# Store waits moved across stage barriers, and one kept identity, in a two-layer decoder kernel

**Trace summary.** How to read it: one execution, slowest core, us unless ns; L and a number is a source line. 1 busy time by engine, 2 the same in 40 slices (tenths; PEclk the granted TensorE clock), 3 DMA queues, 4 the chain that set the end, 5 groups by cost and what they waited for, 6 DMA issues and landing times. The chain is left out here.

```text
span 2881.1 us, 48674 instructions
## 1 busy us (share of the span) xinstructions
PE 2610.5 (91%) x17291; PEld 2102.2 (73%) x17291; DVE 1696.8 (59%) x3807; ACT 1291.3 (45%) x3417; POOL 859.3 (30%) x868
## 2 busy tenths in 40 slices
PE   6999986799998899998999999999999983698895
PEld 4666754699997688886888888888888873455552
DVE  6767787834344666665766666666666657222221
ACT  4777775322223444443655555555555541111221
POOL 3344312000001555553322222222222220344443
PEclk9999998899999999999999999999999995899997
DMA  3110022300012555557512421421231118999976
GB/s 139 42 49 20 20 71 63 101 30 16 30 38 97 177 192 191 187 179 238 159 45 89 143 63 56 142 64 49 87 116 45 38 55 279 257 285 290 296 172 113
DMA packets 227279, 340.07 MB, mean 118 GB/s; under 512 B 24800, under 2 KB 111200, under 8 KB 226528
## 3 DMA queue, kind: packets, MB, share of 16 engines
q1 hardware_dynamic: 209728, 293.56, 32.3%
q0 software_dynamic: 14912, 39.85, 6.7%
q10 hardware_dynamic: 2400, 3.55, 0.4%
HBM read 230.56 MB, written 110.53 MB: 118 GB/s over the span
## 5 line engine op out<-in xcount | busy, mean ns | idle before, releaser
L2057 POOL TENSOR_SCALAR a_prob<-a_prob,a_rinv 128x640 f32<-128x640 f32 (+3 forms) x256 | 253.3, 989 | 750.9 <-DVE a_rinv L2218 750.9
L2208 DVE TENSOR_REDUCE a_mx<-a_s_ps 128x1 f32<-128x640 f32 (+3 forms) x256 | 262.2, 1024 | 251.7 <-PE a_s_ps L2128 245.6
L2081 ACT ACTIVATE a_probT<-a_t_ps 128x512 fp32r<-128x512 f32 (+3 forms) x512 | 237.3, 516 | 349.8 <-PE a_t_ps L2136 349.7
L2224 DVE TENSOR_TENSOR a_probT<-a_t_ps,a_probT 128x512 fp32r<-128x512 f32 (+3 forms) x512 | 276.6, 582 | 44.7 <-ACT a_probT L2081 44.4
L2072 ACT ACTIVATE a_prob<-a_s_ps,a_nb,a_rs 128x640 f32<-128x640 f32 (+3 forms) x256 | 268.0, 1047 | 13.3 <-DVE a_nb L2209 13.3
L137 PE MATMUL a_o_ps<-a_probT,a_v 128*128 128x256 f32 x832 | 246.4, 296 | 0.0
L138 PE MATMUL a_o_ps<-a_probT,a_v 128*128 128x256 f32 x832 | 233.9, 281 | 0.0
L139 PE MATMUL a_o_ps<-a_probT,a_v 128*128 128x256 f32 x832 | 233.8, 281 | 0.0
L2136 PE MATMUL a_t_ps<-h_ident,a_prob 128*128 128x128 f32 x1664 | 225.1, 274 | 2.2 <-POOL a_prob L2057 2.1
L2136 PEld LDWEIGHTS a_t_ps<-h_ident,a_prob 128*128 128x128 f32 x1664 | 194.4, 141 | 25.0 <-POOL a_prob L2057 2.5
L736 PEld LDWEIGHTS a_bank<-a_ident,a_prob 128*128 128x128 f32 x1024 | 112.2, 143 | 123.0 <-ACT a_prob L580 96.4
(11 more groups left out here) (326 smaller groups left out, 7115.9 us busy)
## 6 DMA issues: line engine op xcount, KB each, us to landing
m_ring<-in_w_gate SPq DMA_DIRECT2D x64, 384.0 KB
m_ring<-in_w_up SPq DMA_DIRECT2D x64, 384.0 KB
m_ring<-in_w_down SPq DMA_DIRECT2D x64, 384.0 KB
l_q_hi<-p_turned SPq DMA_DIRECT2D x64, 256.0 KB, 2.4
l_q_lo<-p_turned SPq DMA_DIRECT2D x64, 256.0 KB, 2.1
h_split<-l_q_hi SPq DMA_DIRECT2D x62, 256.0 KB, 3.1
h_split<-l_q_lo SPq DMA_DIRECT2D x62, 256.0 KB, 3.8
l_v_hi<-p_vs SPq DMA_DIRECT2D x32, 256.0 KB, 2.3
```

The source lines that it names most:

```text
L2057: pool.tensor_scalar(prob[:, k % 4, 0:w], prob[:, k % 4, 0:w], rinv[:, k % 4:k % 4 + 1], 1.0, ALU.mult, ALU.mult).then_inc(s["weighted"], 1)
L2081: act.activation(probT[0][:, pair % 2, i * 4:i * 4 + n, k % 2], t_ps[i][:, 0:n * P].rearrange("p (m n) -> p m n", n=P), ACT.Copy).then_inc ...
L2208: step(dve.tensor_reduce(mx[:, k % 4:k % 4 + 1], s_ps[:, k % 2, 0:w], AX.X, ALU.max))
L2224: dve.tensor_tensor(probT[1][:, pair % 2, i * 4:i * 4 + n, k % 2], t_ps[i][:, 0:n * P].rearrange("p (m n) -> p m n", n=P), probT[0][:, pai ...
```

**Starting point.**

| what | value |
|---|---|
| time, median of 3 runs | 2875.52 us (2870.35 to 2885.74) |
| the profiled execution's own time | 2882.89 us |
| its span in the profile | 2881.1 us |
| TensorE matmul busy | 2610.5 us (91%) |
| TensorE weight load busy | 2102.2 us (73%) |
| VectorE busy | 1696.8 us (59%) |
| ScalarE busy | 1291.3 us (45%) |
| GpSimd busy | 859.3 us (30%) |

**Computes.**

```python
x = x + tanh(g_xattn[0]) * L0_xattn(layernorm(x), ctx, mask, ...)  # int8-style q and o projections, 16 heads
x = x + tanh(g_ffn[0])   * L0_ffn(layernorm(x), ...)               # fp4 weights, silu, RMS of the result
x = x + tanh(g_xattn[1]) * L1_xattn(layernorm(x), ctx, ...)        # 16 heads, 4 kv heads, rotary, context + own keys
x = x + tanh(g_ffn[1])   * L1_ffn(layernorm(x), ...)               # 64 experts, top 8, capacity 128
```

**Change tried.** The waits for the last stores leave the ends of the first four stages. They are put into the next stage: before the loads that read those rows (the third load of rows, the last batch of rows, the loop over queries), and before the first instruction that writes memory of the stage before from which a store may still be reading. Two buffers change places in their stages' memory for that. The identity and the exponent are made once, in the first stage, and kept to the end. In the routing stage the reciprocal root and the shift are made in four parts of four columns, each before the batch that uses it.

```diff
 def layer0_attention(nc, d, x_out, h, kept):
-        c = constants(st, nc)
+        c = {**kept, "ones": sb("ones", [P, P], F32)}
...
-                for i in range(3):
+                for i in range(1, 3):
                     sp.wait_ge(stored[i], 16 * NT * len(range(i, B, 3)))
...
+        return stored[(B - 1) % 3], 16 * NT * len(range((B - 1) % 3, B, 3))
 def layer0_ffn(nc, d, x_in, x_out, h, early, rows_stored, c):
...
                 def load_x(u):
+                    if u == 2:
+                        sp.wait_ge(*rows_stored)
...
-                for u in range(2):
-                    sp.wait_ge(stored[u], 16 * (UNITS // 2))
...
-                make_constants(pool, c, consts_made)
...
                 for n in range(EARLY0, PIECES0):
+                    if n == EARLY0 + 3:
+                        act.wait_ge(*rows_stored)
...
-                pe.wait_ge(consts_made, CONSTS)
 def layer1_projections(nc, d, x_in, scr, early, h, rows_stored):
...
+                    if g == 2:
+                        for sem_of_rows in rows_stored:
+                            sp.wait_ge(sem_of_rows, 16 * (UNITS // 2))
...
-                for slot in range(RING_T):
-                    sp.wait_ge(t_stored[slot], 32 * len(range(slot, ITEMS, RING_T)))
                 for u in range(2):
-                    sp.wait_ge(v_stored[u], 32 * TILES)
                     sp.wait_ge(r_stored[u], 16 * (TILES // 2))
...
-                pool.memset(c["ident"][:], 0.0).then_inc(s["consts_made"], 1)
-                pool.memset(c["mhalf"][:], -0.5).then_inc(s["consts_made"], 1)
-                pool.wait_ge(s["consts_made"], 2)
-                pool.affine_select(out=c["ident"][:], ...)
-                pool.tensor_copy(c["identb"][:], c["ident"][:]).then_inc(s["consts_made"], 1)
...
+                            if n_v == 0:
+                                for sem_of_rows in rows_stored:
+                                    act.wait_ge(sem_of_rows, 16 * (UNITS // 2))
...
-                pe.wait_ge(s["consts_made"], 3)
 def layer1_attention(nc, d, x_in, scr, x_out, early, moments, heads_stored):
+        def wait_stored(eng, tiles):
+            for slot in range(RING_T):
+                eng.wait_ge(t_stored[slot], 32 * (tiles * TURNED // RING_T))
+            for u in range(2):
+                eng.wait_ge(v_stored[u], 32 * tiles)
...
+                wait_stored(sp, NT)
                 load_v(0, 0)
...
                 load_rows(sp, early, scr, x_src, 1)
+                wait_stored(sp, TILES)
                 for quad in range(TILES * 4):
...
-                for u in range(2):
-                    sp.wait_ge(x_stored[u], 16 * (TILES // 2))
                 sp.wait_ge(s["zero_stored"], 16 * (OUT_ROWS // P))
...
                 exp(0)
                 exp(1)
+                wait_stored(act, TILES)
 def route(nc, d, x_in, table, out, slots, ring, load, moments, rows_stored, c):
...
                 for b in ORDER:
+                    if b == B - 1:
+                        for u in range(2):
+                            sp.wait_ge(rows_stored[u], 16 * (TILES // 2))
...
-                pool.tensor_tensor(rstd[:], ve[:], mhalf16[:], ALU.pow).then_inc(s["rstd_ready"], 1)
-                make_constants(pool, c, s["consts_made"])
+                for b in ORDER:
+                    pool.tensor_tensor(rstd[:, b * NT:b * NT + NT], ve[:, b * NT:b * NT + NT], mhalf16[:, 0:NT],
+                                       ALU.pow).then_inc(s["rstd_ready"], 1)
...
+                    dve.wait_ge(s["rstd_ready"], j + 1)
+                    dve.scalar_tensor_tensor(shift[:, at], moments[:, at, 0], -1.0, rstd[:, at], ALU.mult,
+                                             ALU.mult).then_inc(s["shifted"], 1)
 def experts(nc, table, out, second, slots, wgu, wd, w_loaded, load, c):
...
-                make_constants(pool, c, s["consts_made"])
...
-                pe.wait_ge(s["consts_made"], CONSTS)
```

More of the change, by code:

```diff
@@ L265, with layer0_attention @@
 PIECES_AT = GROUPS0 - 15
-def layer0_attention(nc, d, x_out, h):
+def layer0_attention(nc, d, x_out, h, kept):
     with ExitStack() as ctx:
@@ L1127, in first_ffn_weights, with layer0_ffn @@
             "left_shift": left_shift, "shift_bits": shift_bits, "mask_bits": mask_bits, "scale_bits": scale_bits, "make_whole": make_whole, "split_high": split_high, "split_low": split_low, "split": split}
-def layer0_ffn(nc, d, x_in, x_out, h, early):
+def layer0_ffn(nc, d, x_in, x_out, h, early, rows_stored, c):
     with ExitStack() as ctx:
@@ L1163, in layer0_ffn @@
         split_lo, down_lo = h["s"]["split_lo"], h["s"]["down_lo"]
-        (consts_made, gate_loaded, gated, x_ready, normed, x_turned, x_hi,
+        (gate_loaded, gated, x_ready, normed, x_turned, x_hi,
          x_lo, gu_done, tanhed, h_made, h_hi, h_lo, y_done, squared, var_ready, rstd_ready, ms_ready, rms_ready,
          y_used, step_dve) = (
-             sem(n) for n in "consts_made gate_loaded gated x_ready normed "
+             sem(n) for n in "gate_loaded gated x_ready normed "
              "x_turned x_hi x_lo gu_done tanhed h_made h_hi h_lo y_done squared var_ready rstd_ready ms_ready "
@@ L1428, in layer0_ffn @@
         st.clear()
+        return stored
 H1 = 16
@@ L1450, with attention_buffers @@
 SHARED_CH = 3
-def attention_buffers(st, nc):
+def attention_buffers(st, nc, c):
     sb, sem = st.sb, st.sem
-    c = {"ident": sb("ident", [P, P], F32), "identb": sb("identb", [P, P], BF16), "mhalf": sb("mhalf", [P, 1], F32)}
     split = [sb(f"split{i}", [P, SHARED_CH * KC * 512], F32R) for i in range(2)]
@@ L1528, in load_rows, with layer1_projections @@
     sp.dma_start(a["x"][:, u], x_src[tile]).then_inc(a["x_loaded"][u], 16)
-def layer1_projections(nc, d, x_in, scr, early, h):
+def layer1_projections(nc, d, x_in, scr, early, h, rows_stored):
     with ExitStack() as ctx:
@@ L1536, in layer1_projections @@
         c = early["c"]
+        vs = [sb(f"vs{i}", [P, 2, 512], F32R) for i in range(2)]
         own = [sb(f"w{i}", [P, CHUNKS - SHARED_CH, KC, 512], F32R) for i in range(2)]
@@ L1554, in layer1_projections @@
         turned = [sb(f"turned{i}", [P, RING_T, 512], F32R) for i in range(2)]
-        vs = [sb(f"vs{i}", [P, 2, 512], F32R) for i in range(2)]
         bank = [ps(f"bank{i}", [P, 512], F32) for i in range(8)]
@@ L1655, in _ @@
             def _(pool):
-                pool.memset(c["ident"][:], 0.0).then_inc(s["consts_made"], 1)
-                pool.memset(c["mhalf"][:], -0.5).then_inc(s["consts_made"], 1)
-                pool.wait_ge(s["consts_made"], 2)
-                pool.affine_select(out=c["ident"][:], in_=c["ident"][:], compare_op=ALU.not_equal, fill=1.0, base=0,
-                                   pattern=[[-1, P]], channel_multiplier=1).then_inc(s["consts_made"], 1)
-                pool.wait_ge(s["consts_made"], 3)
-                pool.tensor_copy(c["identb"][:], c["ident"][:]).then_inc(s["consts_made"], 1)
                 pool.memset(mhalf16[:], -0.5).then_inc(s["consts_made"], 1)
                 pool.memset(early["future"][:], 0.0).then_inc(s["consts_made"], 1)
-                pool.wait_ge(s["consts_made"], 6)
+                pool.wait_ge(s["consts_made"], 2)
                 pool.affine_select(out=early["future"][:], in_=early["future"][:], compare_op=ALU.is_ge, fill=BIG, base=0,
@@ L1934, in layer1_projections @@
         st.clear()
+        return t_stored, v_stored
 def layer1_scratch(nc):
@@ L1947, with layer1_attention @@
 ZERO_QUAD = 12
-def layer1_attention(nc, d, x_in, scr, x_out, early, moments):
+def layer1_attention(nc, d, x_in, scr, x_out, early, moments, heads_stored):
     with ExitStack() as ctx:
@@ L1965, in layer1_attention @@
         prob = sb("prob", [P, 4, M1], F32)
-        probT = [sb(f"probT{i}", [P, 2, M1 // P, 2, P], F32R) for i in range(2)]
         oT = [sb(f"oT{i}", [P, 2, 2, P], F32R) for i in range(2)]
         mx, nb, rsum, rinv = (sb(n, [P, 4], F32) for n in ("mx", "nb", "rsum", "rinv"))
+        probT = [sb(f"probT{i}", [P, 2, M1 // P, 2, P], F32R) for i in range(2)]
         s_ps = ps("s_ps", [P, 2, M1], F32)
@@ L1981, in layer1_attention @@
         x_dst = x_out[0:T].rearrange("(g p) d -> g p d", p=P)
+        t_stored, v_stored = heads_stored
+        def wait_stored(eng, tiles):
[3 more added lines that the diff above has]
+                eng.wait_ge(v_stored[u], 32 * tiles)
         def blocks(k):
@@ L2270, in layer1_attention @@
         st.clear()
+        return x_stored
 E = 64
@@ L2284, with route @@
 HALF = T // 2
-def route(nc, d, x_in, table, out, slots, ring, load, moments):
+def route(nc, d, x_in, table, out, slots, ring, load, moments, rows_stored, c):
     with ExitStack() as ctx:
@@ L2346, in _ @@
                 prefetch(0, 2)
-                sp.wait_ge(s["consts_made"], CONSTS + 2)
+                sp.wait_ge(s["consts_made"], 1)
                 sp.dma_start(table[T:], zeros[:]).then_inc(s["zero_stored"], 16)
@@ L2362, in _ @@
```

(40 more changed lines are left out.)

**Estimate beforehand.** TensorE was taken to bound the long stretches, with savings only at the five joints between stages: 1.2 + 4.0 + 2.4 + 0.9 + 0.4 = 8.9 us, giving 2867 us, range 2857 to 2876 us.

**Outcome.** New time over old: 0.9956, so close to no change.

The changed kernel takes 2863.31 us (median of nine runs, 2859.03 to 2868.23) against 2877.0 us for the kernel before (nine runs, 2868.41 to 2885.74). The ratio is 0.9956 with a 95% interval from 0.9941 to 0.997: 0.44%, or 0.0044 x 2877 = 12.7 us, faster; the two medians as they stand differ by 13.7 us. The profiled execution took 2868.23 us, its span is 2866.4 us.

The account below looks back on a forecast made before the run.

Parts of the forecast that it names:

- the wait for the last store: At the ends of stages: moving it saves 4.0 us from projections to attention 1 and 1.7 us from feed-forward 0 to projections.
- the constants: Identity and exponent made at stage starts: keeping them saves 0.7 us at the projections and 1.2 us at the experts.
- TensorE bounds the long stretches: The change leaves these stretches untouched; what is cut at the five joints, where TensorE stands still, comes off nearly whole.
- the strongest way to a slower kernel: Last stores overlap next loads and moved waits delay SyncE and ScalarE, so joints lose more than gained: near 2882 us.
- the price of a bare barrier: A barrier without a store wait costs 1.6 us, read from VectorE's end to GpSimd's start between routing and experts.
- the forecast of 4.0 us: Projections to attention 1: 5.6 us from last store's issue to next stage becomes 1.6 us with the barrier alone.
- The root in four parts: In routing: brings nothing more, since VectorE's last work ends later and the first rows' load still has to land.

**Why the prediction was right, and which term was too small.**

The forecast was 2867 us, a gain of 8.9 us; the kernel took 2863.31 us, a gain of 12.7 us with an interval from 8.6 to 17.0 us (0.0030 to 0.0059 of 2877 us). The direction, the mechanism and the range held; the sum was on the small side. By the times alone that is not clear of noise, since 8.9 us lies in the interval, but the traces show which term was mis-sized. Here a joint is the stretch from the last computing instruction of a stage to TensorE's first of the next; the five joints took 36.63 us together before and 25.59 us after.

**The main cause is the wait for the last store ahead of each barrier.** SyncE issued the last store and then stood at the end of its stage until it had landed, with all engines waiting for it. With only these waits put back, the kernel took 2874.06 us, 0.9998 of the kernel before [0.9982, 1.0013], though the constants stayed kept. In the traces the five joints are 34.75 us long with the waits and 25.59 us without: 9.2 us. From feed-forward 0 to the projections the stretch from the store's issue to the next stage fell from 3.3 to 0.8 us, so the landing had cost 2.5 us. The Trainium skill, "DMA: Bandwidth & Descriptors", section "Anatomy of one DMA — SWDGE (gpsimd) path", gives a fixed cost of about 2.0 us for a DMA issued from GpSimd and puts most of it down to the receipt of the write. The stores here are issued from SyncE, by another path, and the trace is near that figure: 2.1 to 2.4 us from issue to landing, the moving of 256 KB included, for the stores of the projections (the part on DMA issues of the page of the profile).

**The constants are the smaller part, as forecast.** The forecast was 0.7 us at the projections and 1.2 us at the experts. With only the constants put back the kernel took 2866.28 us, and its joints were 27.79 us together against 25.59: 2.2 us. With the store waits there in both, the joints were 34.75 us with the constants kept and 35.87 us with them made again: 1.1 us. At the projections the constants came to 0.5 us. At the experts the first gather started 1.64 us after VectorE's end without them and 2.72 us with them, 1.1 us, of which 0.4 to 0.8 us reached TensorE. At routing they came to 0.5 us, which the forecast had left out. About 0.4 us of a single joint is chance: the joint to attention 1, where no constants are made, moved by that much, up in one comparison and down in the other. That the joint to the experts gained 1.27 us where 1.2 was forecast is therefore partly luck: in the kernel before, something else held that joint too, as shown below.

**That TensorE bounds the long stretches, and that what is cut from a joint comes off the end, was right.** The changed kernel's TensorE, VectorE and ScalarE were each busy within 3 us of before, and with waits and constants both put back the time was 2876.66 us, 1.0006 of the kernel before. Little was given back later: the overlap of the last stores with the next stage's first loads, the strongest way to a slower kernel, shows only in small rows. The query load that TensorE waits for in attention 1 cost 4.8 us instead of 4.1, and the tables of the projections came 0.7 us later after the stage's start than before, off TensorE's path.

**The step that was mis-sized is the price of a bare barrier.** The forecast read 1.6 us at the joint from routing to experts, as a joint without a store wait, and took it off the other four as the part that stays. In the changed kernel no joint waits for its last stores any more, and the part that stays can be read at each. From the end of SyncE's last issue to the next stage it is 1.01 us into feed-forward 0, 0.80 us into the projections (919.51 to 920.31 us) and 1.76 us into attention 1 (1352.61 to 1354.37 us); into routing, where VectorE ends after SyncE, it is 0.70 us from VectorE's end. A second trace of the changed kernel has 1.01, 0.80, 1.90 and 0.70 us. The rows of the first and the last of these, from the first trace:

```profile
504.20 0.34 SPq L366 DMA_DIRECT2D x<-a_x  x1
505.55 0.34 SPq L1197 DMA_DIRECT2D f_gate<-in_g_ffn  x1
...
2352.20 0.18 DVE L2251 BATCH_NORM_AGGREGATE kept_moments<-a_stats 128x2 f32<-128x6 f32 x1
...
2353.08 4.09 SPq L2350 DMA_DIRECT2D m_ring<-out_rows  x8
```

So 1.6 us was too much by 0.6, 0.8 and 0.9 us at three joints, and the forecast came out too small there by 0.6 to 1.0 us. Into attention 1 the barrier itself is near 1.6 us, so that the forecast of 4.0 us came close by luck; why the barrier is longer there no run shows. With the prices read after in place of the 1.6 us, the forecast's sum comes to the measured one:

| joint | forecast, us | with the barrier as read after, us | measured, us |
|---|---|---|---|
| attention 0 to feed-forward 0 | 0.9 | 1.5 | 1.64 |
| feed-forward 0 to projections | 2.4 | 3.2 | 2.95 |
| projections to attention 1 | 4.0 | 3.8 | 3.75 |
| attention 1 to routing | 0.4 | 1.3 | 1.43 |
| routing to experts | 1.2 | 1.2 | 1.27 |
| together | 8.9 | 11.0 | 11.04 |

The joint from routing to experts, at which the price was read, was not bare. On SyncE's queue of the kernel before, the weight loads of the experts were issued until after VectorE's last instruction, which ended at 2455.67 us:

```profile
2453.93 0.43 SPq L2753 DMA_DIRECT2D m_ring<-in_w_up  x1
2454.40 1.53 SPq L2754 DMA_DIRECT2D m_ring<-in_w_down  x1
```

SyncE was last, at 2455.93 us, and GpSimd began at 2457.27 us, 1.34 us later. In a second trace of the same program the end of this queue and GpSimd's first instruction were

```profile
2447.08 0.80 SPq L2754 DMA_DIRECT2D m_ring<-in_w_down  x1
...
2449.22 0.20 POOL L180 MEMSET e_ident<- 128x128 f32 x1 [87.93 <-POOLq L105]
```

again 1.34 us after SyncE, but 3.48 us after VectorE, which had ended at 2445.74 us. With only the constants put back, SyncE's last issue ended at 2444.85 us, before VectorE at 2447.47 us, and GpSimd began 0.96 us after VectorE.

**The root in four parts brought nothing, as forecast.** It stayed in the run with waits and constants put back, which took 1.0006 of the kernel before. Its first part took 1.01 us instead of 2.92 us for the whole, but in routing ScalarE's first work waited for the rows' load: 4.16 us after the loads began before (2364.89 to 2369.05 us), 4.12 us after (2353.08 to 2357.20 us).

**What stays open.** The joints of the first pair of traces give 11.0 us, those of a second trace of each kernel 38.37 - 25.43 = 12.9 us, and the times 12.7 us. The difference between the pairs is mostly the last joint, which was 11.35 us in one trace of the kernel before and 13.43 us in the other, and 10.1 us in both of the changed kernel: the late end of SyncE's load issues, shown above. Two traces cannot say how often it comes late. The stages themselves differ by more than what is left: attention 0 ended at 504.08 us in one trace of the kernel before and at 500.51 us in the other.

**What to carry to other kernels.**

At the end of a stage, do not wait for a store to land; put that wait before the first load that reads those rows and before the first instruction that writes over the store's source. What it saves is read at each joint, as the stretch from the last issue of the store to the first instruction of the next stage, less a bare barrier. Take the bare barrier's price from a joint where every engine's queue, the issuing one too, was seen to be empty in time, since a queue that is still issuing loads is not counted as busy and looks like barrier. One price need not hold for all joints: here it ran from 0.70 to 1.76 us in one kernel.

**What was not expected of the hardware.**

The same matmuls, at the same granted clock, took a different time with the tiles in other places. In the part of feed-forward 0 in which TensorE never idles, a window (busy us and instructions of PE, PEld, DVE, ACT and POOL, then the granted clock, DMA share, GB/s) of the kernel before shows

```profile
800.00:840.00 40.00, 40.00 (x281) 37.27 (x280) 14.99 (x38) 7.99 (x22) 1.65 (x3) 1.00 0.20 67
```

that of the changed kernel

```profile
800.00:840.00 40.00, 40.00 (x276) 36.99 (x275) 14.59 (x37) 8.65 (x24) 1.65 (x3) 1.00 0.19 67
```

and that of the kernel with waits and constants back and with two stages' tiles in their old places

```profile
800.00:840.00 40.00, 40.00 (x281) 37.27 (x280) 14.45 (x37) 8.31 (x23) 1.65 (x3) 1.00 0.19 67
```

The clock is 1.00, that is 2.4 GHz, in all of them and TensorE is busy throughout, yet the changed kernel's window holds 276 matmuls instead of 281, and the weight loads' busy time is 36.99 instead of 37.27 us; with the old places both are as before again. A longer stretch, the 180 us that begin 200 us after TensorE's first instruction of the stage, holds 1288 to 1291 matmuls in the three traces with the old places and 1266 or 1267 in the five with the new, at clock 1.00 in all. The whole stage has 2704 in each of the eight, so none is missing there. Feed-forward 0 took 405.1 to 406.7 us in three traces with the old places and 409.1 to 411.6 us in five with the new; attention 1 took 1001.5 to 1003.2 us in three with the old order of its buffers and 996.5 to 998.6 us in five with the new. In this kernel the two shifts nearly cancel (4.3 us more and 5.2 us less in the first traces): with the new places and everything else put back, the time was 1.0006 of the kernel before. What in the new places does it, no run here shows.
